# An array for each sparse expert instead of accumulating scatters, in a four-layer transformer kernel

## The diff under test

The seven sparse experts scatter to seven arrays, without accumulation. GpSimd makes a tile of zeros and 28 DMAs of 256 KB clear the arrays during the rotary attention. SyncE reads each array back when its scatters have landed, into two alternating tiles that lie where the dense expert's hidden values were; VectorE adds six of them to the running sum in one addition each, three inside the loop over the experts and three behind it, and the last in four parts ahead of the norm's statistics. The running sum begins with the tokens plus the weighed dense expert, kept in SBUF. Of the subtractions that make the tokens' lower fp16 parts one is done ahead of the routing, one during its exponential, and two in the first two rounds of the search; four dense pieces of TensorE's work instead of five precede the search, and five instead of four follow it. The first expert's list gets its factors ahead of the others'.

```diff
@@ early_weights
+    zero = sb.big("early_zero", [128, 512], FP32)
...
+    def set_zero(pool):
+        nc.gpsimd.memset(zero[:, :], 0.0).then_inc(k.made, 1)
+
+    def clear(sp):
+        sp.wait_ge(k.made, k.MADE + 1)
+        for d in rows_out:
+            for c in range(NCH):
+                sp.dma_start(d.rearrange("(p a) d -> p (a d)", p=128)[:, 512 * c:512 * c + 512], zero[:, :]).then_inc(s.cleared, 16)
@@ rotary_attention
         early.load(sp, 1, w32)
+        early.clear(sp)
         sp.wait_ge(w_pe, 4)
...
         pieces(0, 0)
+        early.set_zero(pool)
         pieces(0, 1)
@@ softmax_routing
+        s.during_exp(dve)
         dve.wait_ge(ezd, eb + 1)
@@ chosen_experts
+    fetched = hd.rearrange("p a f n -> p a (f n)").rearrange("p a (t d) -> p a t d", t=NT)
     def join(dve, c):
-        dve.wait_ge(back[c], 48)
+        dve.wait_ge(summed, SPARSE)
+        dve.wait_ge(back[c], 32)
         ts = slice(4 * c, 4 * c + 4)
-        k.links(dve, nc.vector.tensor_tensor(acc[:, ts, :], acc[:, ts, :], other[:, ts, :], ALU.add))
+        k.links(dve, nc.vector.tensor_tensor(acc[:, ts, :], acc[:, ts, :], fetched[:, (SPARSE - 1) % 2, ts, :], ALU.add))
...
-        for c in range(NCH):
-            ts = slice(4 * c, 4 * c + 4)
-            sp.dma_start(sums[0][:, ts, :], x[:, ts, :]).then_inc(sums_out[0], 16)
-        for c in range(NCH):
-            sp.wait_ge(summed, c + 1)
-            ts = slice(4 * c, 4 * c + 4)
-            sp.dma_start(sums[1][:, ts, :], yd[:, 0, ts, :]).then_inc(sums_out[1], 16)
+        for e in range(SPARSE):
+            sp.wait_ge(scattered[e % 4], scatters(e) + 16 * ST)
+            after(sp, summed, e)
+            if e < SPARSE - 1:
+                sp.dma_start(fetched[:, e % 2, :, :], sums[e][:, :, :]).then_inc(back_loaded[e % 2], 16)
+            else:
+                for c in range(NCH):
+                    ts = slice(4 * c, 4 * c + 4)
+                    sp.dma_start(fetched[:, e % 2, ts, :], sums[e][:, ts, :]).then_inc(back[c], 16)
...
             pool.wait_ge(weighed, e + 1)
-            after(pool, scattered[e % 2], 16 * ST * (e // 2))
+            pool.wait_ge(scattered[e % 4], scatters(e))
             for j in range(ST):
-                nc.gpsimd.indirect_dma_start(sums_d[e % 2][:, :], bass.IndirectOffsetOnAxis(slots[:, ST * e + j:ST * e + j + 1], 0),
-                                             yg[:, e, j, :], None, compute_op=ALU.add).then_inc(scattered[e % 2], 16)
+                nc.gpsimd.indirect_dma_start(sums_d[e][:, :], bass.IndirectOffsetOnAxis(slots[:, ST * e + j:ST * e + j + 1], 0),
+                                             yg[:, e, j, :], None).then_inc(scattered[e % 4], 16)
...
+        pool.wait_ge(early.cleared, early.CLEARED)
         for e in range(SPARSE):
-            if e < 2:
-                pool.wait_ge(sums_out[e], 16 * NCH)
             scatter(e)
...
-        x16_ready(pe)
-        pe.wait_ge(dense_loaded, 16 * DENSE)
-        pe.wait_ge(prepared, 6)
-        dense(5)
+        dense(FB)
...
-        dense(4)
+        dense(5)
         for e in range(4):
             listing(e)
...
-        for n in range(2):
-            act.wait_ge(scattered[n], 16 * ST * ((SPARSE + 1 - n) // 2))
-        for c in range(NCH):
-            ts = slice(4 * c, 4 * c + 4)
-            nc.scalar.dma_start(acc[:, ts, :], sums[0][:, ts, :]).then_inc(back[c], 16)
-            nc.scalar.dma_start(other[:, ts, :], sums[1][:, ts, :]).then_inc(back[c], 16)
...
+            if n < 2:
+                x16_lower(dve, 2 + n)
             dve.wait_ge(cntd, n + 1)
...
-                made = nc.vector.tensor_scalar(yd[:, e, t, :], yd[:, e, t, :], gated[:, e, t:t + 1], None, ALU.mult)
-            made.then_inc(summed, 1)
+                made = nc.vector.scalar_tensor_tensor(acc[:, t, :], yd[:, 0, t, :], gated[:, 0, t:t + 1], x[:, t, :], ALU.mult, ALU.add)
+            if q == CHUNKS - 1:
+                made.then_inc(summed, 1)
+
+        def add_fetched(e):
+            dve.wait_ge(summed, e + 1)
+            dve.wait_ge(back_loaded[e % 2], 16 * (e // 2 + 1))
+            nc.vector.tensor_tensor(acc[:, :, :], acc[:, :, :], fetched[:, e % 2, :, :], ALU.add).then_inc(summed, 1)
...
             weigh(e - 1)
+            if e >= 4:
+                add_fetched(e - 4)
         weigh(SPARSE - 1)
+        for e in range(SPARSE - 4, SPARSE - 1):
+            add_fetched(e)
@@ main
+        sums = [nc.dram_tensor("m0_sums%d" % n, (N, D), FP32, kind="Internal").ap() for n in range(7)]
...
+        r0.during_exp = lambda dve: xs0.lower(dve, 1)
```

More of the change, by code:

```diff
@@ L212, in layer_norm, with early_weights @@
     return s
-def early_weights(nc, sb, sem, k, E, F, dense, w1_d, w2_d):
+def early_weights(nc, sb, sem, k, E, F, dense, w1_d, w2_d, rows_out):
     s = Stage()
@@ L224, in early_weights @@
     at = sb.at
-    sb.at = sb.area.shape[1] - 2 * E * F
+    s.top = sb.at = sb.area.shape[1] - 2 * E * F - 512
+    zero = sb.big("early_zero", [128, 512], FP32)
     s.w1h = w1h = sb.big("early_w1_16", [128, E, 2, F], FP16)
     s.w2h = w2h = sb.big("early_w2_16", [128, E, 2, F], FP16)
-    s.top = sb.area.shape[1] - 2 * E * F
     sb.at = at
+    s.cleared = sem("early_cleared")
+    s.CLEARED = 16 * NCH * len(rows_out)
     loaded = [sem("early_loaded%d" % n) for n in range(STAGED)]
@@ L258, in split @@
         nc.gpsimd.tensor_tensor(wh[:, 1, :], w, wh[:, 0, :], ALU.subtract).then_inc(split_done, 1)
-    s.load, s.split = load, split
+    def set_zero(pool):
[5 more added lines that the diff above has]
+                sp.dma_start(d.rearrange("(p a) d -> p (a d)", p=128)[:, 512 * c:512 * c + 512], zero[:, :]).then_inc(s.cleared, 16)
+    s.load, s.split, s.set_zero, s.clear = load, split, set_zero, clear
     return s
@@ L723, in softmax_routing @@
     s.G_ready, s.G_base = k.share("routing_G_ready", 1)
+    s.during_exp = lambda dve: None
     def wait_loaded(eng):
@@ L766, in softmax_routing, with chosen_experts @@
     return s
-def chosen_experts(nc, sb, sem, k, name, E, F, capacity, x, xT, x_ready, acc, G, G_ready, x16, x16_ready, early, w1_d, b1_d, w2_d, b2_d, index_d, bits_d,
+def chosen_experts(nc, sb, sem, k, name, E, F, capacity, x, xT, x_ready, acc, G, G_ready, x16, x16_ready, x16_lower, early, w1_d, b1_d, w2_d, b2_d, index_d, bits_d,
                    rows_d, sums_d, back, banks):
@@ L827, in chosen_experts @@
     yg = sb.big(name + "_yg", [128, SPARSE, ST, 128], FP32)
-    other = x16.rearrange("p a n -> p (a n)").bitcast(FP32).rearrange("p (t d) -> p t d", t=NT)
+    fetched = hd.rearrange("p a f n -> p a (f n)").rearrange("p a (t d) -> p a t d", t=NT)
     assert sb.at <= early.top
@@ L837, in chosen_experts @@
     lanes, fours, tokens = index[:, 0:128], index[:, 128:128 + ST], index[:, 128 + ST:128 + ST + NT]
-    dense_loaded, y_kept = sem(name + "_dense_loaded"), sem(name + "_y_kept")
+    y_kept = sem(name + "_y_kept")
     consts = sem(name + "_consts_loaded")
-    rows_out, sums_out = sem(name + "_rows_out"), [sem(name + "_sums%d_out" % n) for n in range(2)]
+    rows_out, back_loaded = sem(name + "_rows_out"), [sem(name + "_back%d" % n) for n in range(2)]
     summed = sem(name + "_summed")
@@ L851, in chosen_experts, with fetches, scatters @@
     upper_done, low_done = k.share("experts_h_upper", FB * SPARSE)[0], k.share("experts_h_lower", FB * SPARSE)[0]
-    down, weighed, scattered = k.share("experts_down", CHUNKS + SPARSE)[0], sem(name + "_weighed"), [sem(name + "_scattered%d" % n) for n in range(2)]
+    down, weighed, scattered = k.share("experts_down", CHUNKS + SPARSE)[0], sem(name + "_weighed"), gathered
     def join(dve, c):
-        dve.wait_ge(back[c], 48)
+        dve.wait_ge(summed, SPARSE)
+        dve.wait_ge(back[c], 32)
         ts = slice(4 * c, 4 * c + 4)
-        k.links(dve, nc.vector.tensor_tensor(acc[:, ts, :], acc[:, ts, :], other[:, ts, :], ALU.add))
+        k.links(dve, nc.vector.tensor_tensor(acc[:, ts, :], acc[:, ts, :], fetched[:, (SPARSE - 1) % 2, ts, :], ALU.add))
     s.join = join
+    def fetches(e):
+        return 16 * ST * ((SPARSE + 3 - e % 4) // 4)
+    def scatters(e):
+        return fetches(e) + 16 * ST * (e // 4)
     rows = rows_d.rearrange("(t p) w -> p t w", p=128)
@@ L873, in sync @@
             sp.dma_start(w2d[:, e, :].rearrange("p (f d) -> p f d", f=FB),
-                         w2_d[F * e:F * e + F, :].rearrange("(f p) d -> p f d", p=128)).then_inc(dense_loaded, 16)
+                         w2_d[F * e:F * e + F, :].rearrange("(f p) d -> p f d", p=128)).then_inc(consts, 16)
         for c in range(NCH):
@@ L902, in scatter @@
             pool.wait_ge(weighed, e + 1)
-            after(pool, scattered[e % 2], 16 * ST * (e // 2))
+            pool.wait_ge(scattered[e % 4], scatters(e))
             for j in range(ST):
-                nc.gpsimd.indirect_dma_start(sums_d[e % 2][:, :], bass.IndirectOffsetOnAxis(slots[:, ST * e + j:ST * e + j + 1], 0),
```

(53 more changed lines are left out.)

## The computation

```python
def _L0_ffn_ref(x, Wr, W1, b1, W2, b2):
    B, S, D = x.shape
    E = Wr.shape[1]
    N = B * S
    k = max(MIN_CAPACITY, ceil(N * CAPACITY_FACTOR / E))
    xt = x.reshape(N, D)
    scores = jax.nn.softmax(xt @ Wr, axis=-1)
    G, idx = jax.lax.top_k(scores.T, k)
    X_in = xt[idx]
    h = jax.nn.gelu(jnp.einsum('ekd,edh->ekh', X_in, W1) + b1[:, None, :], approximate=False)
    X_e = jnp.einsum('ekh,ehd->ekd', h, W2) + b2[:, None, :]
    contrib = (G[..., None] * X_e).reshape(E * k, D)
    out = jnp.zeros((N, D), dtype=x.dtype).at[idx.reshape(-1)].add(contrib)
    return out.reshape(B, S, D)
...
x = _layernorm(x + _L0_attn_ref(x, ...), axis=-1)
x = _layernorm(x + _L0_ffn_ref(x, ...), axis=-1)
x = _layernorm(x + _L1_attn_ref(x, ...), axis=-1)
```

## Where the time went without the edit

| quantity | value |
|---|---|
| median of 3 runs | 1105.88 us (1102.85 to 1107.45) |
| the profiled execution: time, span | 1106.5 us, 1104.2 us |
| PE busy | 861.1 us (78%) |
| DVE busy | 741.2 us (67%) |
| ACT busy | 616.3 us (56%) |
| POOL busy | 440.7 us (40%) |
| share of the line of scatters (L905) in the chain that ended last | 3% of the span |
| granted TensorE clock, mean | 0.869 |
| mean DMA rate over the span | 23 GB/s |

### Profiler output for the unedited kernel

One profiled execution on the slowest core, in us unless ns is written; L12 is line 12 of the kernel. 1 busy time (PEld: TensorE's weight loads), 2 busy tenths in 40 slices (PEclk: granted clock), 3 DMA queues, 4 the chain that ended last, 5 costly groups with the idle time before them and its releaser, 6 DMA issues.

```text
span 1104.2 us, 22375 instructions
## 1 busy us (share of the span) xinstructions
PE 861.1 (78%) x7624; PEld 627.7 (57%) x7624; DVE 741.2 (67%) x1771; ACT 616.3 (56%) x1143; POOL 440.7 (40%) x486
## 2 busy tenths in 40 slices
PE   4899999999999978879416137899553269999994
PEld 3677778787788756546305127233342247676763
DVE  5677777777777745657345884444458667888886
ACT  3556666556666644246222216788340447788885
POOL 3544445445555421288850411000340642434342
PEclk9899999999999987989756556799766659999998
DMA  6000000100000002016340000000000000000001
GB/s 223 7 20 20 1 19 0 33 0 0 0 0 1 1 16 64 9 42 142 36 89 1 0 0 1 2 1 2 1 0 1 1 20 11 21 28 20 28 10 38
DMA packets 40090, 25.05 MB, mean 23 GB/s; under 512 B 6216, under 2 KB 37920, under 8 KB 40032
## 3 DMA queue, kind: packets, MB, share of 16 engines
q1 hardware_dynamic: 30880, 18.41, 5.8%
q0 software_dynamic: 4928, 3.79, 2.6%
q10 hardware_dynamic: 4224, 2.10, 0.7%
HBM read 18.19 MB, written 6.09 MB: 22 GB/s over the span
## 4 chain that ended last, share of the span: by engine, by line
PE 48%; DVE 21%; POOL 12%; ACT 9%; issue 7%; DMA 2%; ACTq 0%; SPq 0%; POOLq 0%; DVEq 0%
PE psum L458 9%; PE psum L430 5%; PE psum L1405 4%; PE psum L444 4%; PE psum L1417 4%; POOL m_sums L905 3%; ACT x L195 3%; POOL m_w L1373 3%; PE psum L1945 3%; PE psum L410 2%; ACT area L2060 2%; DVE a_nmax L613 2%; POOL area L658 2%; PE psum L405 2%; DVE area L605 2%
## 5 line engine op out<-in xcount | busy, mean ns | idle before, releaser
L542 ACT ACTIVATE area<-psum,a_nmax 128x128 f32<-128x128 f32 (+2 forms) x192 | 105.0, 582 | 110.6 <-DVE a_nmax L613 96.8
L458 PE MATMUL psum<-area 128*128 128x129 f32 x1152 | 157.4, 282 | 3.2 <-DVE acc L624 1.8
L658 POOL TENSOR_TENSOR area<-area 128x512 f32<-128x512 f32 x64 | 81.0, 1266 | 180.3 <-DVE area L606 180.3
L458 PEld LDWEIGHTS psum<-area 128*128 128x128 f32 x1152 | 138.6, 192 | 13.3 <-issue 3.9
L613 DVE TENSOR_REDUCE a_nmax<-psum 128x1 f32<-128x128 f32 (+7 forms) x128 | 97.0, 758 | 70.5 <-PE psum L433 68.5
L173 POOL TENSOR_TENSOR ln_rstd<-ln_var_eps,half_exponent 128x4 f32<-128x4 f32 x36 | 38.5, 1069 | 239.6 <-DVE ln_var_eps L163 239.1
L430 PE MATMUL psum<-area 128*128 128x512 f16 (+3 forms) x576 | 115.9, 329 | 4.7 <-ACT area L514 3.6
L1501 DVE TENSOR_TENSOR area<-area 128x512 f16<-128x512 f32 x128 | 89.1, 738 | 28.1 <-ACT area L1472 25.1
L1405 PE MATMUL psum<-area 128*128 128x512 f16 x384 | 96.9, 390 | 8.0 <-POOL area L1379 5.7
L1466 ACT ACTIVATE area<-psum,m_b1T 128x512 f32<-128x512 f32 x128 | 85.3, 687 | 30.0 <-DVE area L1501 17.5
L552 ACT ACTIVATE area<-psum 128x128 f32<-128x128 f32 (+2 forms) x192 | 87.0, 489 | 25.8 <-PE psum L444 25.8
(11 more groups left out here) (318 smaller groups left out, 1697.0 us busy)
## 6 DMA issues: line engine op xcount, KB each, us to landing
m_w<-L_ffn_W_in SPq DMA_DIRECT2D x32, 128.0 KB, 2.2
area<-L_ffn_W_in SPq DMA_DIRECT2D x15, 256.0 KB, 3.1
x<-L_attn_x_in SPq DMA_DIRECT2D x4, 256.0 KB, 5.1
m_rows<-x SPq DMA_DIRECT2D x4, 256.0 KB, 2.4
m_sums<-x SPq DMA_DIRECT2D x4, 256.0 KB, 3.4
m_sums<-area SPq DMA_DIRECT2D x4, 256.0 KB, 3.4
acc<-m_sums ACTq DMA_DIRECT2D x4, 256.0 KB, 4.6
area<-m_sums ACTq DMA_DIRECT2D x4, 256.0 KB, 5.8
```

The costliest lines, as they stand in the source:

```text
L458: last = nc.tensor.matmul(o, PT[:, no % RING, j, :], vo[:, b, 4 * g + j, 0:129], start=(g == 0 and j == 0), stop=(4 * g + j == ORDER[p]))
L542: last = nc.scalar.activation(P[:, p % 2, 512 * hf:512 * hf + m], S[sl + hf][:, 0:m], ACT.Exp, bias=nmax[:, p % 2:p % 2 + 1])
L658: nc.gpsimd.tensor_tensor(qk32[:, r % 2, :], t1[:, (r + 1) % 2, :], t2[:, (r + 1) % 2, :], ALU.add).then_inc(qk_sum, 1)
```

## Expected

GpSimd's queue was taken as the bound; with cheaper scatters, the last weighing at 541 us, four scatters 5, landing 1.7, read-back quarters 3.5 and 2 gave 553 against 569, 16 us less. Forecast 1091 us, range 1084 to 1101.

## On the chip

Faster: a run takes 0.53% less time than it did.

The changed kernel takes 1099.15 us (median of 7 runs, 1094.99 to 1102.09) against 1104.82 us before (7 runs): a ratio of 0.9947, 95% interval 0.9932 to 0.9961, which is 4.3 to 7.5 us less. The forecast was 1091 us, in a range of 1084 to 1101: the direction and the range held, but the gain, 5.7 us, is little more than a third of the forecast 15 us. A gain of more than 0.5% was given a chance of 0.85; 0.53% was measured, with an interval of 0.39 to 0.68%, so on which side of 0.5% it lies is open. The profiled execution took 1097.75 us, with a span of 1095.9 us.

What follows compares the result with a forecast made beforehand.

Steps and rivals of the forecast that it cites:

- a scatter without accumulation: GpSimd's 28 scatters behind the token selection: 1.25 us each with the pause, against 1.86; nearest priced row, a gather of 0.94.
- the queue then catches up with the experts: GpSimd's scatter queue: at 1.25 us per scatter with pause it keeps up, so the last weighing, 541 us, sets the end.
- the landing: Behind the four last scatters: 1.7 us until the data has landed, before a first read-back quarter of 3.5 us.
- The search began with less ahead of it: Ahead of the search: 12 instead of 15 dense matmuls and one subtraction of four, 2 us less.
- the dearer dense sum: On VectorE: counted with three additions of about 2.6 us inside the expert loop, together 4.5 us more.
- Forecast at the norm: Read-back quarter the norm waits for: 553 us against 569, so 16 us less.
- The strongest case for a slower kernel: Scatters cost what they did; two last 1 MB read-backs with additions take about 9 us against 3 saved: 1112 us; slower 0.05.
- The other rival: Plain scatter stays at 1.86 us, queue ends near 560; earlier start and smaller read-back remain, some 5 us gained.

## Looking back

### Why the direction was right and the gain a third of the forecast

**What the gain is.** It was forecast that GpSimd's queue was the bound, and that a scatter without accumulation would cost about what an undisturbed gather does, 0.94 us. The first holds, the second at the least: the shortest scatter fell from 1.55 to 0.97 us, the mean from 1.59 to 1.21; with accumulation put back alone the kernel took 1111.33 us, 12.2 more than the changed kernel and 5.8 more than the kernel before. The cheaper scatter is the main cause of the measured 5.7 us, and without it the change would be a loss.

**The step that failed: "the queue then catches up with the experts".** The forecast gave each scatter 1.25 us with its pause, the price of a gather that VectorE leaves alone, let the last weighing at 541 us set the end, and added four scatters and a landing of 1.7 us. The weighing was on time (539.7 us). But scatter plus pause took 1.51 us on average, and GpSimd was behind: when the last expert was weighed it had two of the sixth expert's scatters still to start, and it started its last one at 548.04 instead of about 545. Nothing but its own 0.30 us of issue stood between any two. The reason is the additions that the change itself puts on VectorE. The first of them on VectorE's timeline in the changed kernel:

```profile
522.80 2.28 DVE L1220 TENSOR_TENSOR acc<-acc,area 128x2048 f32<-128x2048 f32 x1
```

GpSimd's timeline beside it, where L931 is the scatters:

```profile
522.12 0.97 POOL L931 DMA_INDIRECT m_sums<-area,m_slots  x1 [0.30 <-issue]
523.39 2.53 POOL L931 DMA_INDIRECT m_sums<-area,m_slots  x1 [0.30 <-issue]
526.23 0.96 POOL L931 DMA_INDIRECT m_sums<-area,m_slots  x1 [0.30 <-issue]
```

The scatter in the middle ends 0.84 us after the addition does (525.92 against 525.08), and so, within 0.01 us, do the three other long ones, beside the additions at 529.57, 535.90 and 542.05 us: they are held until VectorE is done. The four took 5.3 us more than 0.97 each (2.53, 2.53, 2.06 and 2.04). With the additions cut to a sixteenth, and the read-backs whole, the scatters' mean fell from 1.21 to 1.05 us, the last one started 36.6 us after the first instead of 41.3, and the kernel took 1094.44 us; with the read-backs cut to a sixteenth and the additions whole, the mean was 1.30 us. So VectorE's additions lengthen the scatters, and the read-backs' traffic does not. The Trainium skill, in "SBUF — State Buffer", section "Who interferes with whom", says that a VectorE instruction with two inputs in SBUF contends with a GpSimd instruction that reads SBUF; the trace agrees for an indirect DMA, 2.53 us beside the addition against 0.97 without, though no row shows what its issue reads. Even with the small additions no scatter waited for a weighing, since the first one started 2.5 us later in that run. At that run's pace, but from the changed kernel's own start at 506.78 us, the last expert's first scatter would start at about 539.6 us, just when its rows are weighed (an estimate from these two traces).

The kernel before showed the same hold on its gathers, which cost 0.94 us at the least but 1.32 on average. One that started beside a comparison on VectorE ended 0.82 us after it:

```profile
477.62 2.28 DVE L1160 TENSOR_TENSOR area<-area,m_index 128x2048 f16<-128x2048 f32 x1
477.67 3.05 POOL L898 DMA_INDIRECT area<-m_rows,m_slots  x1 [0.30 <-issue]
```

The forecast took the undisturbed price for scatters beside which the change itself puts additions of the same size.

**A term that was too small: the landing.** The forecast took 1.7 us from the end of the last issue to the landing, as before. It took 4.4 (549.0 to 553.4 us), because the 1 MB read-back of the sixth expert started at the same moment. With read-backs of 64 KB instead of 1 MB the last scatter landed 1.3 us after its issue ended.

**A cost that the forecast left out: SyncE's queue.** The read-backs moved from ScalarE's queue to SyncE's, where they stand ahead of the parameter loads of all later stages. These loads began at 555.45 us instead of 499.20, and the weight quantization, which waits for the last of them, started 6.96 us after VectorE had nothing else left. With 22 of the 26 loads issued ahead of the read-backs, and nothing else altered, the last load was issued at 558.37 instead of 567.97 us and not waited for; the kernel took 1095.30 us, ratio 0.9913 against 0.9947, and the way from the addition of the norm's second quarter to the next attention's head-mask product fell from 17.5 us to the 14.2 of before: 3.3 us.

**What was gained early and lost again.** The search began with less ahead of it, as forecast: the first list was ready at 458.07 instead of 460.84 us. But the 28 gathers took 39.1 us of GpSimd instead of 37.0, and the first scatter started only 0.7 us earlier (506.78 against 507.45). The trace points to the dearer dense sum: a gather that started beside it at 496.16 us took 3.53 us, while before, beside its cheaper counterpart, none took more than 1.05. No run tried it.

**The sum.** Forecast at the norm: 16 us. The last issue ended 3.0 us later than forecast and its landing took 2.7 more, and 10.4 us came out at the addition of the norm's second quarter (558.63 instead of 569.05 us). SyncE's queue took 3.3 more: 7.1 us at the head-mask product, which lies within the 4.3 to 7.5 us of the timed runs.

**The rivals.** The strongest case for a slower kernel was that scatters would cost what they did, the last one starting 3 us earlier all the same, and that two read-backs and their additions would line up behind it for 9 us: 1112 us. With accumulation put back alone 1111.33 us were measured, but that the number fits is luck. There the scatters cost more than before (1.78 us instead of 1.59), the last one landed 5.1 us later than before (567.05 against 561.96), and from its landing to the addition of the norm's second quarter it took 5.1 us instead of 7.1. The rest was lost in SyncE's queue. The other rival, that with dear scatters some 5 us would still be gained, is not borne out by the same run.

### What to carry to other kernels

When a queue is the bound and the change makes its entries cheaper, price the entries beside the work that the same change adds elsewhere, not from entries that ran undisturbed. Work moved to another engine's queue delays everything that stands behind it there: before moving waits to a queue, look at what its next instructions are and who waits for them. A semaphore shared by many loads turns the last of them into the condition for the first user.

### What the runs showed of the hardware that was not expected

Accumulation costs GpSimd 0.58 us for an indirect scatter of 128 rows of 512 B (1.55 against 0.97 us at the least; the changed kernel and the one with accumulation put back scatter the same rows to the same places). It also shows in the packets: the software queue of the kernel before and of the one with accumulation put back each had 4,928 packets for 3.79 MB, the changed kernel 1,792 for the same bytes. From before and after, that is 112 packets less for each of the 28 scatters (3,136 / 28).

A two-input addition of 128x2048 float32 on VectorE (2.28 us) holds an indirect DMA on GpSimd that starts during it until 0.84 us after its own end, so almost the whole issue comes after the addition; this held in four of four cases. A scatter that had started before the addition kept its 0.97 us, though in two cases 0.76 and 0.79 us of it were still to come. The accumulating scatter was held in the same way, 3.23 and 3.27 us instead of 1.55 for two of them in the kernel with accumulation put back, each ending 1.43 us after the addition.
